# Eight steps per PSUM buffer, and an input gate summed in PSUM, in a two-layer recurrent kernel

## The diff under test

- A PSUM buffer holds eight steps; the hand-over to layer 1 stays at four steps (`HC`). The lag stays eight.
- The input gate's state products go in two passes of eight matmuls, one for the state's high part, as soon as that is there, and one for the low part. Both are added in the same PSUM columns, which ScalarE reads directly; VectorE's pair sum for that gate is gone.
- Order on TensorE per step: input gate high, f, g, input gate low, o. Order on ScalarE: f, i, g, o.
- VectorE multiplies f by the cell; the scan then multiplies i by g and adds.
- The rows of biases are zero-filled to 128 partitions.
- State matmuls are written over the step before and the present one, not over a spare area. Several of TensorE's waits fall away; new ones are on `z_f_ready`, `h0_high` and `i_ready`.

```diff
-    CH = 4
-    LAG = 2 * CH
+    CH, HC = 8, 4
+    LAG = CH
...
 # ScalarE
-                    act.wait_ge(z_i_ready, t + 1)
-                    act.activation(i_gate[:, :], z_i[:, :], ACT.Sigmoid, scale=1 / ACC)
-                    act.wait_ge(z_g_ready, t + 1)
-                    act.activation(g_new[:, :], z_g[:, :], ACT.Tanh, scale=1 / ACC).then_inc(g_ready, 1)
-                    act.wait_ge(z_f_ready, t + 1)
-                    act.activation(odd(f_pairs), z_f[:, :], ACT.Sigmoid, scale=1 / ACC).then_inc(cell_terms, 1)
+                    act.wait_ge(z_f_ready, t + 1)
+                    act.activation(f_gate[:, :], z_f[:, :], ACT.Sigmoid, scale=1 / ACC).then_inc(f_ready, 1)
+                    act.wait_ge(i_summed, t + 1)
+                    act.activation(halves(odd(i_pairs)), s_i[c % 2][:, tt], ACT.Sigmoid,
+                                   scale=1 / ACC).then_inc(i_ready, 1)
+                    act.wait_ge(z_g_ready, t + 1)
+                    act.activation(even(cell_terms_at), z_g[:, :], ACT.Tanh, scale=1 / ACC).then_inc(cell_terms, 1)
...
 # VectorE
-                    dve.wait_ge(i_summed, t + 1)
-                    add_parts(z_i, s_i[p0][:, tt], z_i_ready)
+                    dve.wait_ge(f_summed, t + 1)
+                    add_parts(z_f, s_f[par][:, tt], z_f_ready)
...
-                    dve.wait_ge(f_summed, t + 1)
-                    add_parts(z_f, s_f[p0][:, tt], z_f_ready)
+                    dve.wait_ge(f_ready, t + 1)
+                    V.tensor_tensor(odd(cell_terms_at), f_gate[:, :], odd(cell), ALU.mult).then_inc(cell_terms, 1)
...
-                    dve.wait_ge(g_ready, t + 1)
-                    V.tensor_tensor(cell_pairs[t % 2][:, 1:1 + 2 * S].rearrange("p (s two) -> p s two", two=2)[:, :, 1],
-                                    i_gate[:, :], g_new[:, :], ALU.mult).then_inc(cell_terms, 1)
...
-                                           in1=halves(t_cell[:, :]), op0=ALU.mult, op1=ALU.mult)
+                                           in1=halves(t_cell[:, :]), op0=ALU.mult, op1=ALU.mult).then_inc(h0_high, 1)
+
+                    if t % HC == 0 and t // HC >= 2:
+                        dve.wait_ge(x1_sum, t // HC - 1)
+                    if t % HC == HC - 1 and (u + 1) // HC >= 2:
+                        dve.wait_ge(out_ready, (u + 1) // HC - 1)
...
 # TensorE
+            def here(sums, tt, j):
+                return sums[:, max(tt - 1, 0):tt + 1, j]
...
+            def recurrent_input(par, tt, part):
+                n = min(tt, 1) + 1
+                for j, m in enumerate(I):
+                    for q in range(PART):
+                        for k in range(K):
+                            ins = mm(here(s_i[par], tt, j), tile("wh0", q, k, m),
+                                     h0_parts[:, k, :, part].unsqueeze(1).to_broadcast([P, n, B]))
+                return ins
...
+                if l0:
+
+                    if t > 0:
+                        pe.wait_ge(h0_high, t)
+                    recurrent_input(par, tt, 0)
+                if tt == 7:
+                    second_inputs(early, 13, 15)
+                if l0:
+
                     if t > 0:
                         pe.wait_ge(h0_ready, t)
-                    recurrent(s_i[p0][:, tt], I, "wh0", h0_parts).then_inc(i_summed, 1)
+                    recurrent(s_f[par], tt, F, "wh0", h0_parts).then_inc(f_summed, 1)
+                    recurrent(s_g[par], tt, G, "wh0", h0_parts).then_inc(g_summed, 1)
+                    recurrent_input(par, tt, 1).then_inc(i_summed, 1)
+
+
+                    pe.wait_ge(z_f_ready, t + 1)
+                    recurrent(s_o[par], tt, O, "wh0", h0_parts).then_inc(o_summed, 1)
...
+                    if l0:
+                        pe.wait_ge(i_ready, t + 1)
+                    recurrent(s_hid[par], tt, HID, "wh1", h1_parts).then_inc(hid_summed, 1)
```

More of the change, by code:

```diff
@@ L18, in recurrent_layers @@
     PART = 2
-    CH = 4
-    CHUNK = CH * S
-    CHUNKS = STEPS // CH
-    LAG = 2 * CH
-    RING = 2 * CH
+    CH, HC = 8, 4
+    CHUNK = HC * S
+    CHUNKS = STEPS // HC
+    FULL = STEPS // CH
+    LAG = CH
+    RING = 2 * HC
     M0, M1 = 8, 6
@@ L68, in recurrent_layers @@
         z_g = sb("z_g", [P, S])
-        z_i = sb("z_i", [P, S])
         z_f = sb("z_f", [P, S])
@@ L73, in recurrent_layers @@
         z_out = sb("z_out", [P, S])
-        g_new = sb("g_new", [P, S])
-        i_gate = sb("i_gate", [P, S])
+        f_gate = sb("f_gate", [P, S])
         o_gate = sb("o_gate", [P, S])
-        cell_pairs = [sb(f"cell_pairs{i}", [P, 2 * S + 2]) for i in range(2)]
-        f_pairs = sb("f_pairs", [P, 2 * S])
+        i_pairs = sb("i_pairs", [P, 2 * S])
+        cell_terms_at = sb("cell_terms_at", [P, 2 * S])
+        cell = sb("cell", [P, 2 * S])
         t_cell = sb("t_cell", [P, S])
@@ L93, in recurrent_layers, with section @@
         SECTION = CH * S * PART
[L94 to L108, removed]
+        b_ih = [bank(f"b_i_hid{i}") for i in range(2)]
+        b_gu = [bank(f"b_g_out{i}") for i in range(2)]
+        b_fo = [bank(f"b_f_o{i}") for i in range(2)]
+        b_mem = [bank(f"b_mem{i}") for i in range(2)]
+        def section(banks, first):
+            return [t[:, first:first + SECTION].rearrange("p (t m b q) -> p t m b q", t=CH, m=K, q=PART) for t in banks]
+        s_i = [t[:, 0:SPAN].rearrange("p (t m b) -> p t m b", t=CH, m=K) for t in b_ih]
+        s_hid = section(b_ih, SPAN)
+        s_g, s_out = section(b_gu, 0), section(b_gu, SECTION)
+        s_f, s_o = section(b_fo, 0), section(b_fo, SECTION)
+        terms = [t[:, :].rearrange("p (t m b two q) -> p t m b two q", t=CH, m=K, two=2, q=PART) for t in b_mem]
         s_cand, s_mem = [t[:, :, :, :, 0] for t in terms], [t[:, :, :, :, 1] for t in terms]
         def terms_of(par, tt):
-            return b_om[par][:, SECTION + 4 * S * tt:SECTION + 4 * S * (tt + 1)]
+            return b_mem[par][:, 4 * S * tt:4 * S * (tt + 1)]
         dma_x0, dma_x, dma_small = sem("dma_x0"), sem("dma_x"), sem("dma_small")
@@ L249, in _ @@
                 if c >= 3:
[L250 to L253, removed]
+                    pool.wait_ge(h1_whole, (c - 2) * HC)
+                    first = ((c - 3) * HC + LAG) % RING
+                    pool.tensor_tensor(chunk(c - 3).rearrange("p (t s) -> p t s", t=HC), h1_all[:, first:first + HC, :, 1],
+                                       chunk(c - 3).rearrange("p (t s) -> p t s", t=HC), ALU.add).then_inc(out_ready, 1)
         @block.scalar
@@ L307, in _ @@
             dve.wait_ge(dma_small, 48)
-            for pairs in cell_pairs:
-                V.memset(pairs[:, :], 0.0)
+            V.memset(cell[:, :], 0.0).then_inc(cell_ready, 1)
             c3 = halves(cond[:, :])
@@ L345, in slot @@
                 c, tt = t // CH, t % CH
-                p0, p1 = c % 2, (c - LAG // CH) % 2
+                par = c % 2
                 l0, l1 = t < STEPS, 0 <= u
[L349 to L352, removed]
                 if l0:
-                    dve.wait_ge(i_summed, t + 1)
-                    add_parts(z_i, s_i[p0][:, tt], z_i_ready)
+                    dve.wait_ge(f_summed, t + 1)
+                    add_parts(z_f, s_f[par][:, tt], z_f_ready)
                 if 0 < u:
+                    if t - 2 >= STEPS and (u - 1) % HC == 0:
+                        dve.wait_ge(out_ready, (u - 1) // HC - 1)
                     second_state(u - 1)
@@ L413, in tile @@
                 return wparts[n][:, q, k, m * P:(m + 1) * P]
[L415 to L428, removed]
-                for n in range(lo, hi):
[L430 to L435, removed]
@@ L438, in _, with bias_mm, highs @@
[L438 to L444, removed]
+            def bias_mm(o, first, count, start):
+                mm(o, bias_rows[:, :], chosen[:, first * SPAN:(first + count) * SPAN], start=start)
+            def highs(t, first, count):
+                return t[:, first:first + count * SECTION].rearrange("p (n q) -> p n q", q=PART)[:, :, 0]
@@ new lines, in biases_i_hid, with biases_g_out, biases_f_o, biases_mem @@
+            def biases_i_hid(par):
+                bias_mm(b_ih[par][:, 0:SPAN], 0, 1, True)
+                bias_mm(highs(b_ih[par], SPAN, 1), 1, 1, False)
+            def biases_g_out(par):
+                bias_mm(highs(b_gu[par], 0, 2), 2, 2, True)
+            def biases_f_o(par):
+                bias_mm(highs(b_fo[par], 0, 2), 4, 2, True)
+            def biases_mem(par):
+                bias_mm(highs(b_mem[par], 0, 2), 6, 2, True)
+            PER = PART * K * K
+            X = 5 * PER
@@ new lines, in first_inputs @@
+            def first_inputs(c, lo, hi):
+                if c >= FULL:
+                    return
+                par = c % 2
+                values = x_parts[:, c * CH // XG % 2, :, c * CH % XG:c * CH % XG + CH]
+                if lo == 0:
+                    pe.wait_ge(x_split, c * CH // XG + 1)
+                for n in range(lo, min(hi, 2 * PER)):
```

(124 more changed lines are left out.)

77 lines of the change are left out of this document (24 added, 53 removed).

## The computation

```python
# layer 0, per step                      # layer 1, per step (x is layer 0's sum)
a = x_t @ Wx + b + h @ Wh                fused = sigmoid(concat([x_t, h]) @ w_W + w_b)
i, f, o = sigmoid of three quarters      hid, out = halves of fused
g = tanh(last quarter)                   mem = x_t @ wx_W + wx_b + hid * (h @ wh_W + wh_b)
c = f * c + i * g                        h = out * h + (1 - out) * tanh(mem)
h = o * tanh(c)
```

## Baseline

| what | value |
|---|---|
| median of 3 runs | 1283.69 us (1283.25 to 1284.02) |
| the profiled execution's own time | 1283.11 us |
| its span, first to last instruction | 1281.1 us |
| TensorE matmul busy | 1139.2 us, 89% of the span, 36360 instructions |
| VectorE busy | 1121.4 us, 88%, 8208 instructions |
| ScalarE busy | 884.1 us, 69%, 4102 instructions |
| GpSimd busy | 312.5 us, 24%, 1074 instructions |
| mean granted TensorE clock | 0.985 of full speed |

### Its profile

The page is one execution under the profiler, slowest core; times in us unless marked ns, Lnnn a source line. Parts: engine busy times, 40 slices in busy tenths (PEclk is TensorE's granted clock), DMA queues, the critical chain, the costliest instruction groups (busy, mean ns, idle before and its releaser), DMA issues.

```text
span 1281.1 us, 86943 instructions
## 1 busy us (share of the span) xinstructions
PE 1139.2 (89%) x36360; PEld 1032.8 (81%) x36360; DVE 1121.4 (88%) x8208; ACT 884.1 (69%) x4102; POOL 312.5 (24%) x1074
## 2 busy tenths in 40 slices
PE   4899999999999999999999999999999999999995
PEld 3788888888888888888888888888888888888884
DVE  5888888888888888888888888888888888888886
ACT  4677777777777777777777777767777776777774
POOL 3122222222221222221222221222222222212211
PEclk8999999999999999999999999999999999999997
DMA  6000000000000000000000000000000000000000
GB/s 248 4 8 8 9 4 9 8 8 9 8 4 9 8 9 9 4 8 8 9 8 8 5 8 8 9 8 9 4 9 9 8 8 9 4 8 9 8 9 6
DMA packets 6072, 17.64 MB, mean 14 GB/s; under 512 B 784, under 2 KB 4912, under 8 KB 5296
## 3 DMA queue, kind: packets, MB, share of 16 engines
q1 hardware_dynamic: 5680, 12.09, 2.5%
HBM read 7.89 MB, written 4.19 MB: 9 GB/s over the span
## 4 chain that ended last, share of the span: by engine, by line
PE 63%; DVE 31%; issue 4%; ACT 1%; DMA 0%; DVEq 0%; POOLq 0%; POOL 0%; ACTq 0%
PE b_g_hid L410 24%; PE b_i L410 17%; PE b_o_mem L410 12%; PE b_f_out L410 10%; DVE z_hid L301 8%; DVE h_parts L383 6%; DVE h_parts L391 5%; DVE z_out L301 4%; DVE h_all L385 3%; DVE h_parts L339 1%; DVE h_parts L335 1%; DVE z_i L301 1%; DVE h_all L329 0%; DMA stage<-wx 0%; DVE wx_parts L296 0%
## 5 line engine op out<-in xcount | busy, mean ns | idle before, releaser
L410 PE MATMUL b_g_hid<-h_parts,wh_parts 128*128 128x32 f16 x8192 | 367.0, 177 | 18.8 <-DVE h_parts L339 18.5
L410 PE MATMUL b_o_mem<-h_parts,wh_parts 128*128 128x32 f16 x8192 | 360.0, 176 | 0.0
L410 PE MATMUL b_f_out<-h_parts,wh_parts 128*128 128x32 f16 x8192 | 360.0, 176 | 0.0
L410 PEld LDWEIGHTS b_g_hid<-h_parts,wh_parts 128*128 128x128 f16 x8192 | 274.8, 96 | 58.9 <-DVE h_parts L339 41.0
L410 PE MATMUL b_i<-h_parts,wh_parts 128*128 128x32 f16 x4096 | 187.6, 178 | 107.2 <-DVE h_parts L391 90.4
L410 PEld LDWEIGHTS b_o_mem<-h_parts,wh_parts 128*128 128x128 f16 x8192 | 277.4, 96 | 0.0
L410 PEld LDWEIGHTS b_f_out<-h_parts,wh_parts 128*128 128x128 f16 x8192 | 277.4, 96 | 0.0
L410 PEld LDWEIGHTS b_i<-h_parts,wh_parts 128*128 128x128 f16 x4096 | 136.4, 96 | 167.9 <-DVE h_parts L391 167.9
L241 POOL TENSOR_TENSOR xs<-h_all,xs 128x64 f32<-128x64 f32 x128 | 40.8, 319 | 912.3 <-DVE h_all L385 912.3
L267 ACT ACTIVATE i_gate<-z_i 128x16 f32<-128x16 f32 x512 | 110.5, 216 | 143.5 <-DVE z_i L301 143.5
L301 DVE TENSOR_REDUCE z_i<-b_i 128x16 f32<-128x32 f32 x512 | 98.2, 192 | 79.1 <-PE b_i L410 50.0
(11 more groups left out here) (55 smaller groups left out, 2217.7 us busy)
## 6 DMA issues: line engine op xcount, KB each, us to landing
out<-xs SPq DMA_DIRECT2D x32, 128.0 KB, 1.7
xs<-x SPq DMA_DIRECT2D x1, 3840.0 KB, 17.0
stage<-wx SPq DMA_DIRECT2D x1, 1024.0 KB, 4.8
stage<-wh SPq DMA_DIRECT2D x1, 1024.0 KB, 5.6
stage<-wx SPq DMA_DIRECT2D x1, 768.0 KB, 7.0
stage<-wh SPq DMA_DIRECT2D x1, 768.0 KB, 8.4
xs<-x SPq DMA_DIRECT2D x1, 256.0 KB, 5.1
bias<-biases SPq DMA_DIRECT2D x2, 8.0 KB, 4.3
```

Source lines behind the costliest of these rows:

```text
L410: return nc.tensor.matmul(o, w, rhs, start=start, stop=True, skip_group_check=True)
```

## A guess before measuring

The prediction took a loop of dependences, 2.415 us a step, as the bound, with ScalarE still holding the scan. Winning 0.02 us a step, 10 us over 512 steps, gave 1273 us, range 1248 to 1294 us.

## Measured

Change in run time: -5.1%.

The kernel with the change takes 1219.07 us (median of 4 runs, 1216.88 to 1220.35) against 1283.86 us before, a ratio of 0.949 (95% interval 0.948 to 0.951). The profiled execution took 1216.88 us.

The account below looks back on a forecast made before the run.

Parts of the forecast that it names:

- ScalarE still holds the scan, so only 0.02 us a step is won: Ahead of the scan: ScalarE's third activation still holds it without the 192 ns pair sum; 0.02 us a step, 10 us won.
- The biases: At start-up: GpSimd builds twice the bias selection; nothing added for it, 1 to 3 us at worst.
- The high part's matmuls fall into the old wait, barely: On TensorE: eight matmuls, 0.20 us from group to group, fit in the 0.31 us wait for the state's low part.
- TensorE's fuller order makes layer 1's products late: On TensorE: layer 1's or f's products 0.04 us late each step, adding 20 us, ending at 1304 us; slower, chance 0.25.
- Start-up: Before the steps: twice the bias selection built on GpSimd; nothing added, 1 to 3 us at worst.

## Afterwards

### Why the prediction was wrong

The forecast was faster, 1273 us, and the kernel took 1219.1 us. The way was right and the size was off by a factor of six. The steps of it, one by one:

**"ScalarE still holds the scan, so only 0.02 us a step is won" is the step that failed.** It read three activations of 0.22 us in a row as a full engine. In the kernel before, each activation came 0.20 to 0.22 us after the start of its own pair sum, because VectorE put layer 1's operations between the sums; the wait did not show, since the activation before was still drawn as busy. After the change the three start 0.16 and 0.08 us apart. VectorE's fixed order held the scan. In the kernel before, the scan needed three pair sums, and the third, f's, began 0.44 us after the first; after the change it needs two, and the second, g's, begins 0.24 us after the first. The mean stretch from the first pair sum to the scan fell from 0.945 to 0.784 us, by 0.161 us and not 0.02. In the old kernel this part of the change alone (no pair sum for the input gate, and f first) took off only 26.9 us (1256.4 us), as 0.09 us of the 0.13 us won ahead of the scan came back behind it. One operation more in that stretch, a second pair sum of g, made the changed kernel 25 us slower (1244.0 us). The Trainium skill's page "ScalarE: Activation LUTs", section "What ACT_TABLE_LOAD costs", states that back-to-back activations overlap by about 93 ns; the trace agrees in kind, with overlaps of 0.05 and 0.11 us after the change.

**The gain has several causes, and the first brings less than half.** Put into the old kernel one after the other, the parts measured as follows; the fifth line is the changed kernel with the input gate in one pass, the last the changed kernel itself:

| step | time | difference |
|---|---|---|
| kernel before | 1283.3 us | |
| no pair sum for the input gate, f first (input gate without its low parts) | 1256.4 us | -26.9 |
| VectorE's two waits moved away from the first pair sum | 1247.5 us | -8.9 |
| biases over 128 rows | 1225.3 us | -22.2 |
| eight steps per buffer, inputs spread anew, fewer TensorE waits | 1209.4 us | -15.9 |
| second pass for the input gate, high part early: the whole change | 1219.1 us | +9.6 |

So the main cause is the shorter order on VectorE ahead of the scan, 27 us of 64, and next to it stand the bias matmuls over 128 rows, 22 us. Dropping the sum and taking f first were not tried apart. The kernel in the third line spread from 1242.1 to 1248.5 us, so the two differences beside it are good to some 5 us. The 15.9 us of the fifth line were not split by runs. In the traces some 10 us of them are pauses: in the kernel of the fourth line TensorE stood idle for 4.3 us in 500 us ahead of o's matmuls, up to 0.6 us at a time and waiting for nothing that the profile shows, and in the kernel of the fifth line it has no such pause there. What causes the pauses was not tested.

**The biases were not in the sum at all.** The forecast took them for a matter of start-up. In the old kernel they come every fourth step, right ahead of layer 1's products. Weights of 64 rows between weights of 128 delayed these by 0.20 us against biases over 128 rows, at the same number of columns. Widening the rows alone, in the old kernel with the two VectorE parts, took off 22.2 us.

**VectorE's waits were not in the sum either.** With two waits ahead of the first pair sum, in two steps of four, that sum came 0.07 us later although they had been met 8 us or more before. Moving the waits alone made the old kernel 7.9 us faster (1275.4 us). TensorE shows the same: with a wait that is met 0.29 us earlier left ahead of the wait for the state's low part, the kernel with the input gate in one pass took 1256.6 us, and without it 1209.4 us. The Trainium skill's page "Perfetto Trace Analysis", section "Identifying Dependency Chains", states that an instruction that waits on several engines may get semaphore instructions in front of it. The traces show such instructions, 0.02 us long on VectorE and 0.05 us on TensorE, where both waits are for VectorE; each holds the second of the two waits, the one that blocks.

**"The high part's matmuls fall into the old wait, barely" held.** TensorE went from 89% to 97% busy. The second pass and its early start cost 9.6 us against one pass with nothing early, although TensorE in that kernel waits for the low part 55 us in 500 us. The early start pays for the second pass; it is not what made the kernel faster. With the high part's matmuls moved behind f and g, and a wait left over, the kernel took 1357.6 us; with one pass and the same leftover wait it took 1256.6 us.

**"TensorE's fuller order makes layer 1's products late", the way to slower, was real and smaller than the gain.** The stretch from the scan to the state's high part grew from 0.508 to 0.566 us, because VectorE now waits there for layer 1's products.

**Start-up** was put at 1 to 3 us at worst, and that held: the first pair sum came 1.6 us later, though the first matmul on the state came 3.8 us later.

### What to carry to other kernels

A row of busy instructions is not a full engine: compare each start with the moment its own input was ready, and if they follow it closely, the engine that feeds them sets the pace. Look at the rare steps as well as the usual one, since weights of another row count or a wait that has long been met can cost as much as an operation in every step. When an experiment removes work, remove the waits that belonged to it, or it measures them. Where two waits must stand in a row, write the one that ends last first.

### What the runs showed that was not expected

- A wait that is already met costs about 0.07 us if it stands directly ahead of the one that blocks, on VectorE (low part to first pair sum 0.36 instead of 0.29 us in its last interval) and on TensorE (0.14 instead of 0.05 us from the low part to f). The second of two waits in a row stands in an instruction of its own (0.05 us on TensorE, 0.02 us on VectorE), and the instruction that follows it holds the first. With two matmuls between the two waits it cost nothing. Nor did it with the order turned round: in the old kernel with both VectorE parts, TensorE waits for the low part first and for a sum of layer 1 second, and f starts 0.06 us after the low part, as without a second wait. On TensorE the whole loss was 47 us: 0.073 us a step between low part and first pair sum, and 0.028 us ahead of the scan, which 448 steps at 0.07 us (31 us) don't cover; why the scan's stretch grew too was not tested, but half of that lies in the one step of sixteen of the last point below, in which it is 1.27 instead of 1.03 us.
- Going from 128 to 64 weight rows took 0.08 us more than staying, and going back 0.12 us more.
- Two pair sums in a row (the kernel with the second pair sum of g), each shown as 0.17 to 0.18 us, start 0.08 us apart on VectorE.
- The granted clock was 0.91 to 0.98 in most stretches of 100 us of the kernel with the high part late, in which TensorE was busy 91 to 93% of the time, and 1.00 in the kernel before at 91%. Busy time alone does not tell the two apart, and the reason stays open.
- In one step of sixteen one or two VectorE operations take up to 0.47 us instead of some 0.18 us. In all ten traces they lie beside GpSimd's instructions on the next sixteen inputs; in the last such step, which has no next inputs, the stretch from first pair sum to scan is as short as in the others. In the kernel after, that stretch has 1.03 us in such a step instead of 0.76 us, and in the kernel with the second pair sum of g 1.35 instead of 0.82 us. That GpSimd causes it was not tested. One such step of the kernel after:

```profile
435.49 0.91 POOL L226 TENSOR_TENSOR x_parts<-x_scaled,x_parts 128x128 f16<-128x128 f32 x2
...
435.56 0.43 DVE L360 TENSOR_TENSOR cell_terms_at<-f_gate,cell 128x16 f32<-128x16 f32 x1
...
436.10 0.38 DVE L367 TENSOR_TENSOR_SCAN cell<-i_pairs,cell_terms_at 128x32 f32<-128x32 f32 x1
```
